# A vision tower with slice attention and experts: patches as the moving operand, the expert bias summed in PSUM, and stores of 96 rows from H

## The chip, the cores and the metric

The kernel runs on 1 core of one Trainium2 chip. The metric is the time of one execution in microseconds on the device, the median of several runs.

## What is computed

128 images of 3 x 224 x 224 are cut into 196 patches of 768 numbers each and embedded in 128 dimensions. A class token is put ahead, four transformer layers and a layer norm follow, a second token goes ahead (198 tokens), then a slice attention, and at the end a mixture of experts that takes one of 16 experts for each image. The parts that the change touches:

```python
patches = x.reshape(B, 3, GRID, P, GRID, P)
patches = patches.transpose(0, 2, 4, 1, 3, 5).reshape(B, NPATCH, 3 * P * P)
tok = patches @ conv_w + conv_b
...
scores = softmax(mean(x, axis=1) @ Wg + bg, axis=-1)
idx = argmax(scores, axis=-1)
gate = take_along_axis(scores, idx[:, None], axis=-1)
y = einsum('bsd,bdo->bso', x, We[idx]) + be[idx][:, None, :]
return gate[:, :, None] * y
...
h = h + _L0_ffn_ref(_layernorm(h, axis=-1), ...)
```

All of it is in float32.

## The kernel before

H holds all tokens in SBUF from the embedding to the last add: 99 partitions, two tiles of 128 columns for each image (the first has patches 0 to 98; the second has patches 99 to 195 in its first 97 rows, then the class token in row R_CLS = 97 and the second token in row R_OUT = 98). The work goes by pairs of images, so by four tiles, and 64 pairs. Each engine has its own program, written out by hand, and they are held together by counting semaphores; the order on an engine is the order of its program, and a wait stops all that stands behind it there. SP issues every DMA.

*Embedding* (L1304 to L1317, 128 images, four patch buffers in U). SP loads the patches of an image, 128 x 6 x 196 numbers or 602,112 bytes, as soon as emb_done frees the buffer. TensorE takes a chunk of patches as the stationary operand and wc as the moving one: six chunks for each of the two tiles, into PSUM bank b. A float32 matmul is two instructions in the trace (two passes), so 24 for an image. VectorE adds the position row and the bias from PSUM into H (L608, L610). ScalarE has nothing to do here.

*Gate* (64 pairs). VectorE takes the statistics of H and keeps mean and inverse deviation (mvall, rall). POOL centres into x1e (L583), ScalarE scales it (L1290), TensorE sums over the tokens with one-column matmuls (L1740). x1e has two buffers. The last sum is followed by a chain that all engines wait for: means, logits, maximum, its index, the gate value (L1044 to L1055), then a one-hot row times the gate, its transpose, the matmul with the 16 bias rows be, and copies (L1057 to L1061). SP stores gate, index and gated bias gbe in HBM, waits for all three, and loads gate and index back in the layout that the experts need (L430 to L435).

*Experts* (64 pairs). VectorE normalises the four tiles of a pair into z (L1069, one buffer). TensorE turns them into PSUM (L1760), ScalarE copies them to zT (L1300, two buffers), TensorE reads the expert's number of each image into a register (value_load, L1767) and multiplies by its weights we (L1769, two matmuls an image, eight passes a pair). TensorE's order is expert(p), turn(p + 1), expert(p + 1). In the meantime SP loads the gated bias of the pair to 99 partitions (GB, L438, two buffers), POOL adds it to H (L592), and VectorE adds gate times PSUM to H into an output buffer OB (L1080, two buffers). SP then stores OB in four DMAs, and a later pair's add waits for them by o_out:

```python
sp.dma_start(dst[2:2 + TT], ob[:, :, 0, :]).then_inc(o_out[b], 16)                       # L446, 99 rows
sp.dma_start(dst[2 + TT:NT], ob[0:R_CLS, :, 1, :]).then_inc(o_out[b], 16)                # L447, 97 rows
sp.dma_start(dst[1:2], ob[R_CLS:R_CLS + 1, :, 1, :]).then_inc(o_out[b], 16)              # L448, 1 row
sp.dma_start(dst[0:1], ob[R_OUT:R_OUT + 1, :, 1, :]).then_inc(o_out[b], 16)              # L449, 1 row
```

A row is 2 x 512 bytes, one for each image. SP's loop is: wait for POOL's add of pair p, load the bias of pair p + 2, wait for VectorE's add of pair p, the four stores.

## Time and profile before

| what | us |
|---|---|
| median of 3 runs | 7222.25 (7220.35 to 7223.32) |
| profiled execution | 7220.73 |
| its span | 7218.9 |
| TensorE matmuls, weight loads | 6506.2 (90%), 5257.3 (73%) |
| VectorE | 5665.5 (78%) |
| ScalarE | 4304.1 (60%) |
| POOL | 2498.2 (35%) |

The span is the time from the first to the last instruction of the profiled execution. A busy time is the union of an engine's instructions; matmuls overlap in the pipeline, so a mean duration of a matmul is longer than the time after which the next one starts. The shares are means over stages that differ much: in the last 380 us the engines are less busy than before, and TensorE's clock is at half.

### The profile page before, as it was taken

Reading aid. Unit: us, or ns where it says so; the run is one execution under the profiler, and the core shown is the slowest. Engines: PE = TensorE matmul, PEld = TensorE weight load, DVE = VectorE, ACT = ScalarE, POOL = GpSimd, SP = SyncE. Lnnn points to the kernel's source line nnn. Section 1 sums busy time; section 2 is a strip of 40 time slices with the busy share of each in tenths; the row PEclk is TensorE's granted clock in tenths of the full one; section 3 lists DMA queues with packets and bytes.
Section 4 is the critical chain, followed back from the end, with each engine's and each line's share of the span. In section 5 each row is a group of like instructions: output and inputs, shape, how many; then the busy total and the mean of one; then the engine's idle time right before and its main releaser. Section 6 shows DMA issues by size and latency. Waiting matters only on the chain.

```text
span 7218.9 us, 212147 instructions
## 1 busy us (share of the span) xinstructions
PE 6506.2 (90%) x62893; PEld 5257.3 (73%) x62894; DVE 5665.5 (78%) x18268; ACT 4304.1 (60%) x8643; POOL 2498.2 (35%) x2251
## 2 busy tenths in 40 slices
PE   8999999998999999899999989999995099998654
PEld 8977777776777777677777767777764078887633
DVE  1288888787888888788888778888877888887543
ACT  0067777666777776677777557777763045554300
POOL 0032222263222226322222542222245744444622
PEclk9999999999999999999999989999998599998555
DMA  6644444203444430344443024444400000000011
GB/s 217 217 127 130 129 130 129 80 0 108 128 131 128 131 100 0 89 131 128 130 129 116 2 68 130 128 130 128 131 6 13 0 0 0 0 0 0 7 52 50
DMA packets 565778, 623.12 MB, mean 86 GB/s; under 512 B 84150, under 2 KB 515814, under 8 KB 565670
## 3 DMA queue, kind: packets, MB, share of 16 engines
q1 hardware_dynamic: 565670, 621.82, 29.0%
q8 instruction: 51, 0.84, 0.0%
q14 instruction: 57, 0.47, 0.0%
HBM read 400.77 MB, written 220.66 MB: 86 GB/s over the span
## 4 chain that ended last, share of the span: by engine, by line
PE 81%; SPq 5%; issue 4%; DVE 4%; ACT 4%; POOL 1%; DMA 1%; DVEq 0%; ACTq 0%; POOLq 0%
PE ps L1390 13%; PE ps L1365 12%; PE ps L1405 12%; PE ps L1542 5%; PE ps L1314 5%; PE ps L1431 3%; PE ps L1551 3%; PE ps L1446 3%; PE ps L1337 3%; SPq L448 3%; PE ps L1330 2%; PE ps L1332 2%; ACT U L1216 2%; PE ps L1594 2%; PE ps L1689 2%
## 5 line engine op out<-in xcount | busy, mean ns | idle before, releaser
L1141 ACT ACTIVATE U<-ps 99x396 f32<-99x396 f32 x4096 | 1992.9, 500 | 746.6 <-PE ps L1390 695.6
L704 DVE TENSOR_REDUCE mx<-ps 99x2 f32<-99x394 f32 x4096 | 2206.4, 563 | 237.3 <-PE ps L1365 206.3
L482 POOL TENSOR_TENSOR rstd<-ve,half 99x4 f32<-99x4 f32 x704 | 721.5, 1025 | 3427.0 <-DVE ve L675 2771.3
L1365 PE MATMUL ps<-QK 96*99 96x198 f32 x8192 | 1576.2, 285 | 11.6 <-DMA QK<-parts_d 7.6
L1390 PE MATMUL ps<-QK 112*99 112x198 f32 x8192 | 1573.7, 284 | 7.7 <-ACT QK L1131 3.7
L1365 PEld LDWEIGHTS ps<-QK 96*99 96x99 f32 x8192 | 1059.5, 168 | 335.6 <-issue 210.8
L1390 PEld LDWEIGHTS ps<-QK 112*99 112x99 f32 x8192 | 1041.8, 166 | 296.6 <-issue 147.3
L1405 PE MATMUL ps<-U 99*32 99x198 f32 (+1 forms) x16384 | 953.8, 339 | 0.5
L1405 PEld LDWEIGHTS ps<-U 99*32 99x32 f32 (+1 forms) x16384 | 392.5, 109 | 215.1 <-ACT U L1141 2.0
L1551 PE MATMUL ps<-w,U 128*99 128x128 f32 x4096 | 489.5, 273 | 0.0
L1551 PEld LDWEIGHTS ps<-w,U 128*99 128x99 f32 x4096 | 457.1, 167 | 1.2 <-issue 0.7
L1542 PE MATMUL ps<-yT,w 128*128 128x396 f32 x1024 | 405.3, 520 | 57.9 <-ACT yT L1208 57.9
L627 DVE BATCH_NORM_STATS2 bnst<-H 99x6 f32 (+1 forms) x1792 | 388.4, 279 | 74.3 <-ACT x1e L1290 49.9
L1131 ACT ACTIVATE QK<-ps 32x792 fp32r<-32x792 f32 x512 | 421.6, 823 | 17.7 <-PE ps L1378 5.2
L1216 ACT ACTIVATE U<-ps,cols 128x396 f32<-128x396 f32 x512 | 288.2, 589 | 164.7 <-PE ps L1542 162.9
L1314 PE MATMUL ps<-wc,U 128*99 128x128 f32 (+1 forms) x3072 | 337.0, 273 | 19.1 <-POOL M L473 19.1
L654 DVE SCALAR_TENSOR_TENSOR parts<-ps,cols,parts 128x396 fp32r<-128x396 f32 x512 | 319.3, 624 | 42.1 <-ACT parts L1110 38.6
L488 POOL TENSOR_TENSOR H<-H,fbrow 99x512 f32 (+1 forms) x256 | 325.4, 1271 | 75.9 <-DVE z L641 64.5
L1314 PEld LDWEIGHTS ps<-wc,U 128*99 128x99 f32 (+1 forms) x3072 | 336.8, 166 | 18.7 <-issue 18.7
L488 POOL TENSOR_TENSOR H<-H,pbrow 99x512 f32 x256 | 328.7, 1284 | 40.0 <-POOL z L498 40.0
L1431 PE MATMUL ps<-ident,oraw 128*99 128x128 f32 x2048 | 325.7, 281 | 2.5 <-ACT oraw L1147 2.5
L641 DVE TENSOR_SCALAR z<-H,mv,rstd 99x128 f32 (+1 forms) x1024 | 285.6, 343 | 44.3 <-PE ps L1534 44.1
(171 smaller groups left out, 11191.5 us busy)
## 6 DMA issues: line engine op xcount, KB each, us to landing
parts_d<-parts SPq DMA_DIRECT2D x256, 792.0 KB, 3.3
QK<-parts_d SPq DMA_DIRECT2D x1536, 99.0 KB, 2.2
QK<-parts_d SPq DMA_DIRECT2D x3072, 49.5 KB, 2.1
U<-in_patches SPq DMA_DIRECT2D x128, 588.0 KB, 3.7
GB<-gbe_d SPq DMA_DIRECT2D x64, 99.0 KB
out_h<-OB SPq DMA_DIRECT2D x64, 99.0 KB
out_h<-OB SPq DMA_DIRECT2D x64, 97.0 KB
out_h<-OB SPq DMA_DIRECT2D x128, 1.0 KB
```

Source lines behind the costliest of these rows:

```text
L482: nc.gpsimd.tensor_tensor(rstd[:, b, :], ve[:, b, :], half[:, :], ALU.pow).then_inc(s_pw, 1)
L488: nc.gpsimd.tensor_tensor(H[:, ds(p * 4, 4), :], H[:, ds(p * 4, 4), :], row[:, :].unsqueeze(1).to_broadcast([TT, 4, DIM]), ALU.add).then_i ...
L704: nc.vector.reduce_max(mx[:, qt, 2 * t:2 * t + 2], bank(S_BANK + u % 2, TT, W2).rearrange("p (e m) -> p e m", e=2)[:, :, 0:VT], AX.X).then ...
L1141: nc.scalar.activation(PT[:, v, :], bank(T_BANK + v % 2, TT, W2), ACT.Exp, scale=SCALE).then_inc(probs_ready, 1)
L1216: nc.scalar.activation(gT[:, b, c, :], bank(2 + c, 128, W2), ACT.Gelu, bias=cols[:, 6 + c:7 + c]).then_inc(mlp_gelu, 1)
L1314: last = nc.tensor.matmul(ps[0:rows, b, t * DIM:(t + 1) * DIM], patch[:, b, c, t * TT:t * TT + rows], wc[:, c, :], start=(c == 0), stop=(c ...
L1365: last = nc.tensor.matmul(ps[0:TT, S_BANK + u % 2, e * NT:(e + 1) * NT], QK[0:96, b, t, 0, jj * NT + qt * TT:jj * NT + (qt + 1) * TT], QK[ ...
L1390: last = nc.tensor.matmul(ps[0:TT, T_BANK + v % 2, e * NT:(e + 1) * NT], QK[0:112, sb_, t, 1 + e, sj * NT + kt * TT:sj * NT + (kt + 1) * T ...
L1405: last = nc.tensor.matmul(ps[32 * i:32 * i + 32, O_BANK, g * NT:(g + 1) * NT], Vx[0:K, vb, 2 * vj + kt, 4 * g + i, :], PT[0:K, 2 * w + i / ...
L1431: last = nc.tensor.transpose(ps[0:TT, R_BANK, (2 * qt + g) * DIM:(2 * qt + g + 1) * DIM], oraw[:, g * NT + qt * TT:g * NT + (qt + 1) * TT] ...
L1542: nc.tensor.matmul(bank(2 + c, 128, W2), w1[:, c * 128:(c + 1) * 128], yT[:, :], start=True, stop=True).then_inc(mlp_hidden, 1)
L1551: last = nc.tensor.matmul(ps[0:TT, 4 + b, t * DIM:(t + 1) * DIM], gT[:, b, c, t * TT:(t + 1) * TT], w2[:, c, :], start=(c == 0), stop=(c = ...
```

## The change

- Embedding: wc becomes the stationary operand and all 196 patches of an image the moving one (6 matmuls, 12 passes), which gives the image with its 128 dimensions on the partitions. ScalarE copies it from PSUM to embT (two buffers, in oraw, which the tower uses later), TensorE turns it in two transposes, one image later, and VectorE adds from PSUM as before. Banks 0 and 1 take the product, 4 and 5 the turned tiles.
- Bias: after the last slice addition SP loads be twice, on two partitions. ScalarE (three ACTIVATEs over 2 x 2048 ahead of its gate loop) and POOL (one sum after its own) split it into a rounded part on one partition and the rest on the other. Each expert begins with an f32r matmul of 2 rows and 256 columns that puts the bias into the accumulator, and the two products are summed onto it. The one-hot row, its transpose, its product with be, gbe, GB and POOL's additions go.
- Experts: VectorE normalises two of the four tiles of a pair, ScalarE the other two, into the two buffers of x1e; turning runs two pairs ahead. VectorE's add writes into H, and there is no OB.
- Stores: two DMAs of 96 rows for each pair, from H; rows 96 to 98 of the first tile and rows 96, 97 and 98 of the second in four DMAs for every eight pairs. No wait for them but the last.

The diff, cut to what is spoken of:

```diff
@@ tiles
+        embT = oraw[:, :].rearrange("p (b t) -> p b t", b=2)
...
+        bias2 = Lw[0:2, :, :, :].rearrange("p b t n -> p (b t n)").rearrange("p (e n) -> p e n", e=NE)
+        biasr = wo2[0:2, :, :, :].rearrange("p a h n -> p (a h) n").bitcast(f32r)
...
+        ones2 = sb("ones2", [2, TT], f32r)
...
-        GB = sb("GB", [TT, 2, 2, DIM])
-        OB = sb("OB", [TT, 2, 4, DIM])
+        zz = x1e[:, :, :, 0:DIM]
+        mrall = sb("mrall", [TT, 2 * IMGS])
@@ block.sync
-            sp.wait_ge(g_dv, 9)
+            sp.wait_ge(sl_added, START + NPAIR)
+            sp.dma_start(bias2, D["be"].unsqueeze(0).to_broadcast([2, NE, DIM])).then_inc(bias_in, 16)
+
+            sp.wait_ge(g_dv, 5)
             sp.dma_start(gate_d.rearrange("a n -> n a"), gate[:, :]).then_inc(g_out, 16)
             sp.dma_start(idx_d.rearrange("a n -> n a"), topi[:, 0:1]).then_inc(g_out, 16)
-            sp.dma_start(gbe_d, gbe[:, :]).then_inc(g_out, 16)
-            sp.wait_ge(g_out, 48)
+            sp.wait_ge(g_out, 32)
...
-            def load_gbe(p, b):
-                sp.dma_start(GB[:, b, :, :], gbe_d[ds(p * 2, 2), :].unsqueeze(0).to_broadcast([TT, 2, DIM])).then_inc(gb_in[b], 16)
...
-            def store(p, b):
+            EVEN = 96
+            RUN = 8
+
+            def store(p):
+
                 sp.wait_ge(exp_added, START + p + 1)
-                ob = OB[:, b, :, :].rearrange("p (i two) d -> p i two d", two=2)
+                hh = H[0:EVEN, ds(p * 4, 4), :].rearrange("p (i two) d -> p i two d", two=2)
                 dst = out[ds(p * 2, 2), :, :].rearrange("i t d -> t i d")
-                sp.dma_start(dst[2:2 + TT], ob[:, :, 0, :]).then_inc(o_out[b], 16)
-                sp.dma_start(dst[2 + TT:NT], ob[0:R_CLS, :, 1, :]).then_inc(o_out[b], 16)
-                sp.dma_start(dst[1:2], ob[R_CLS:R_CLS + 1, :, 1, :]).then_inc(o_out[b], 16)
-                sp.dma_start(dst[0:1], ob[R_OUT:R_OUT + 1, :, 1, :]).then_inc(o_out[b], 16)
...
+                sp.dma_start(dst[2:2 + EVEN], hh[:, :, 0, :]).then_inc(rows_out, 16)
+                sp.dma_start(dst[2 + TT:2 + TT + EVEN], hh[:, :, 1, :]).then_inc(rows_out, 16)
+
+            def store_rest(p0):
+
+                hh = H[:, ds(p0 * 4, 4 * RUN), :].rearrange("p (i two) d -> p i two d", two=2)
+                dst = out[ds(p0 * 2, 2 * RUN), :, :].rearrange("i t d -> t i d")
+                sp.dma_start(dst[2 + EVEN:2 + TT], hh[EVEN:TT, :, 0, :]).then_inc(rest_out, 16)
+                for at, row in ((NT - 1, R_CLS - 1), (1, R_CLS), (0, R_OUT)):
+                    sp.dma_start(dst[at:at + 1], hh[row:row + 1, :, 1, :]).then_inc(rest_out, 16)
+            with sp.Fori(0, NPAIR // RUN) as r:
+                for i in range(RUN):
+                    store(r * RUN + i)
+                store_rest(r * RUN)
@@ block.gpsimd
-                    pool.wait_ge(gb_in[b], 16 * r + 16)
-                    pool.wait_ge(exp_normed, START + p + 1)
-                    for i in range(2):
-                        hh = H[:, ds(p * 4 + 2 * i, 2), :]
-                        last = nc.gpsimd.tensor_tensor(hh, hh, GB[:, b, i:i + 1, :].to_broadcast([TT, 2, DIM]), ALU.add)
-                    last.then_inc(exp_bias_in, 1)
...
+            pool.wait_ge(bias_high, 2)
+            nc.gpsimd.tensor_tensor(biasr, biasr.bitcast(f32), bias2, ALU.add).then_inc(bias_split, 1)
@@ block.vector
-            def renorm(p):
-                dve.wait_ge(exp_normedT, START + p)
-                for t in range(4):
-                    last = nc.vector.tensor_scalar(z[:, t, :], H[:, ds(p * 4 + t, 1), :].rearrange("p a d -> p (a d)"),
+            def renorm(p, b):
+                dve.wait_ge(exp_normedT, START + p - 1)
+                for t in range(2):
+                    last = nc.vector.tensor_scalar(zz[:, b, t, :], H[:, ds(p * 4 + t, 1), :].rearrange("p a d -> p (a d)"),
...
-            def gated(p, b, r):
+            def gated(p, b):
                 dve.wait_ge(exp_out, START + p + 1)
-                dve.wait_ge(exp_bias_in, START + p + 1)
-
-                dve.wait_ge(o_out[b], START + 64 * r)
                 for i in range(2):
+                    hh = H[:, ds(p * 4 + 2 * i, 2), :]
                     last = nc.vector.scalar_tensor_tensor(
...
+                        out=hh, in0=ps[0:TT, 2 + b, 2 * i * DIM:(2 * i + 2) * DIM].rearrange("p (t d) -> p t d", t=2),
+                        scalar=gateb[:, ds(p * 2 + i, 1)], in1=hh, op0=ALU.mult, op1=ALU.add)
                 last.then_inc(exp_added, 1)
@@ block.scalar
+            with act.Fori(0, IMGS // NBUF) as it:
+                for b in range(NBUF):
+                    act.wait_ge(emb_done, it * NBUF + b + 1)
+                    act.wait_ge(emb_turned, START + it * NBUF + b - 1)
+                    nc.scalar.activation(embT[:, b % 2, 0:NPATCH], bank(b % 2, 128, NPATCH), ACT.Identity).then_inc(emb_copied, 1)
...
+            act.wait_ge(bias_in, 16)
+            act.wait_ge(w_pl, 2)
+            nc.scalar.activation(biasr, bias2, ACT.Identity).then_inc(bias_high, 1)
+            act.wait_ge(bias_high, 1)
+            nc.scalar.activation(biasr, biasr.bitcast(f32), ACT.Identity, scale=bpick[:, 1:2])
+            nc.scalar.activation(bias2, bias2, ACT.Identity, scale=bpick[:, 0:1]).then_inc(bias_high, 1)
...
+            def renorm(p, b):
+                act.wait_ge(exp_normedT, START + p - 1)
+                for t in (2, 3):
+                    last = nc.scalar.activation(zz[:, b, t, :], H[:, ds(p * 4 + t, 1), :].rearrange("p a d -> p (a d)"),
+                                                ACT.Identity, bias=mrall[:, ds(p * 4 + t, 1)],
+                                                scale=rall[:, ds(p * 4 + t, 1)])
+                last.then_inc(exp_normed_act, 1)
@@ block.tensor
+            def emb(img, b, k):
+                pe.wait_ge(p_in[b], k)
+
+                pe.wait_ge(emb_copied, START + img - 1)
+                for c in range(KCH):
+                    last = nc.tensor.matmul(bank(b % 2, 128, NPATCH), wc[:, c, :], patch[:, b, c, :],
+                                            start=(c == 0), stop=(c == KCH - 1))
+                last.then_inc(emb_done, 1)
+
+            def emb_turn(img, b):
+                pe.wait_ge(emb_copied, START + img + 1)
+                pe.wait_ge(embedded, START + img - 1)
+                for t, rows in ((0, TT), (1, R_CLS)):
+                    last = nc.tensor.transpose(ps[0:rows, 4 + b % 2, t * DIM:(t + 1) * DIM],
+                                               embT[:, b % 2, t * TT:t * TT + rows], ident[:, :])
+                last.then_inc(emb_turned, 1)
...
-                    for t, rows in ((0, TT), (1, R_CLS)):
-                        for c in range(KCH):
-                            last = nc.tensor.matmul(ps[0:rows, b, t * DIM:(t + 1) * DIM],
-                                                    patch[:, b, c, t * TT:t * TT + rows], wc[:, c, :],
-                                                    start=(c == 0), stop=(c == KCH - 1))
-                    last.then_inc(emb_done, 1)
...
+                    nc.tensor.matmul(ps[0:TT, 2 + b, 2 * i * DIM:(2 * i + 2) * DIM].rearrange("p (t n) -> p t n", t=2),
+                                     ones2[:, :], biasr[:, ds(e, 1), :].to_broadcast([2, 2, DIM]), start=True, stop=False)
                     for t in (2 * i, 2 * i + 1):
                         last = nc.tensor.matmul(ps[0:TT, 2 + b, t * DIM:(t + 1) * DIM], zT[:, b, t * TT:(t + 1) * TT],
...
             turn(0, 0)
+            turn(1, 1)
             with pe.Fori(0, NPAIR // 2 - 1) as r:
                 for b in (0, 1):
                     expert(2 * r + b, b)
-                    turn(2 * r + b + 1, 1 - b)
+                    turn(2 * r + b + 2, b)
```

## Rows read from the trace of the kernel before

**Rows 1.** timeline of the embedding: start us, us, engine, line, work, [idle before]
```profile
28.75 0.29 DVE L608 TENSOR_TENSOR H<-ps,addend 99x128 f32 x1 [2.13 <-PE ps L1314]
...
31.37 0.29 DVE L608 TENSOR_TENSOR H<-ps,addend 99x128 f32 x1 [2.13 <-PE ps L1314]
```

**Rows 2.** stretches, expert stage: engines' busy us (instructions), clock, DMA share, GB/s
```profile
7000.00:7050.00 50.00, 26.41 (x104) 19.96 (x104) 21.64 (x52) 4.00 (x8) 12.32 (x18) 0.50 0.18 54
```

**Rows 3.** chain that ended last, 7100 us to the end, by line
```profile
by line: SPq L448 49.3%; issue 10.7%; SPq L449 10.1%; SPq L438 6.5%; SPq L446 6.3%; SPq L447 4.6%; DMA out_h<-OB 2.7%; SPq L452 0.9%; DVE OB L1080 0.4%; DVEq L37 0.3%; SPq L456 0.3%; DVEq L1078 0.0%
```

**Rows 4.** timeline of the expert stage: stores and the add
```profile
7000.21 0.23 SPq L447 DMA_DIRECT2D out_h<-OB  x1
...
7006.73 3.07 SPq L448 DMA_DIRECT2D out_h<-OB  x1
7007.52 0.87 DVE L1080 SCALAR_TENSOR_TENSOR OB<-ps,gateb,H 99x256 f32<-99x256 f32 x2 [3.51 <-DMA out_h<-OB]
...
7011.97 0.23 SPq L447 DMA_DIRECT2D out_h<-OB  x1
```

**Rows 5.** stretches of 1 us in that stage: us, clock, DMA share, GB/s
```profile
7000.50:7001.50 1.00, 0.50 0.47 139
...
7003.50:7004.50 1.00, 0.50 0.07 22
```

**Rows 6.** timeline of TensorE in the MLP, and L1542's durations
```profile
1453.44 0.83 PE L1542 MATMUL ps<-yT,w 128*128 128x396 f32 x2
...
L1542 PE MATMUL ps<-yT,w x56: 496/497/596, 1449.9 to 1499.6; 128*128 128x396 f32 x56
```

**Rows 7.** page, costliest groups: the tower's transposes of 128 columns
```profile
L1431 PE MATMUL ps<-ident,oraw 128*99 128x128 f32 x2048 | 325.7, 281 | 2.5 <-ACT oraw L1147 2.5
```

**Rows 8.** stretches of the start, first patches loading: last two are share, GB/s
```profile
9.00:11.00 2.00, 0.00 (x0) 0.00 (x0) 0.00 (x0) 0.00 (x0) 0.55 (x2) 1.00 1.00 400
```

**Rows 9.** slice to gate: timeline, and groups of ScalarE in the slice stage
```profile
6647.56 0.69 DVE L984 TENSOR_TENSOR H<-H,ps 99x512 f32<-99x512 f32 x1 [3.71 <-PE ps L1689]
...
6651.91 1.28 ACT L1290 ACTIVATE x1e<-x1e,rstd 99x128 f32<-99x128 f32 x4 [10.97 <-POOL x1e L583]
...
L1271 ACT ACTIVATE Sm<-Sm,nmx 128x128 f32<-128x128 f32 x88 | 34.2, 390 | 47.9 <-DVE nmx L968 47.9
L1255 ACT ACTIVATE Lw<-Lw 99x1024 f32<-99x1024 f32 x23 | 24.3, 1057 | 24.9 <-POOL Lw L559 24.9
```

**Rows 10.** timeline of the chain from gate to experts
```profile
6819.14 0.29 DVE L1057 TENSOR_SCALAR onehot<-iota,topf,gate 128x16 f32<-128x16 f32 x1
...
6821.39 0.33 SPq L430 DMA_DIRECT2D gate_d<-gate  x1
...
6832.98 1.12 DVE L1069 TENSOR_SCALAR z<-H,mvall,rall 99x128 f32<-99x128 f32 x4 [11.62 <-DMA idxrow<-idx_d]
```

**Rows 11.** timeline of two early experts: zT's copy and the weight loads
```profile
6840.24 0.50 ACT L1300 ACTIVATE zT<-ps 128x396 f32<-128x396 f32 x1 [4.38 <-PE ps L1760]
...
6841.65 1.71 PEld L1769 LDWEIGHTS ps<-we,zT 128*99 128x99 f32 x8 [2.12 <-issue]
...
6859.41 0.83 PEld L1769 LDWEIGHTS ps<-we,zT 128*99 128x99 f32 x4 [1.89 <-issue]
...
6860.42 0.83 PEld L1769 LDWEIGHTS ps<-we,zT 128*99 128x99 f32 x4 [0.17 <-issue]
```

**Rows 12.** f32r over 198 columns: timeline of the tower, and L1365's durations
```profile
1001.79 0.35 PE L1365 MATMUL ps<-QK 96*99 96x198 f32 x2
...
L1365 PE MATMUL ps<-QK x10: 253/257/337, 1000.0 to 1004.7; 96*99 96x198 f32 x10
```

**Rows 13.** stretches at the slice stage's end: the clock follows the counts
```profile
6643.90:6647.30 3.40, 3.40 (x16) 3.39 (x16) 0.00 (x0) 0.00 (x0) 0.00 (x0) 0.51 0.00 0
6647.30:6650.60 3.30, 0.22 (x2) 0.00 (x0) 2.71 (x15) 0.00 (x0) 0.75 (x1) 1.00 0.00 0
```

**Rows 14.** timeline of the last issue
```profile
7215.19 0.57 SPq L449 DMA_DIRECT2D out_h<-OB  x1
```

More of the change, by code:

```diff
@@ L167, in vit_slice_moe @@
         idx_d = nc.dram_tensor("idx_d", [1, IMGS], mybir.dt.uint32).ap()
-        gbe_d = nc.dram_tensor("gbe_d", [IMGS, DIM], f32).ap()
         ps = ctx.enter_context(nc.psum_tensor("ps", [128, 8, 512], f32))
@@ L312, in vit_slice_moe @@
         g_in = sem("g_in")
-        gb_in = [sem(f"gb_in{i}") for i in range(2)]
-        o_out = [sem(f"o_out{i}") for i in range(2)]
+        bias_in = sem("bias_in")
+        bias_high = sem("bias_high")
+        bias_split = sem("bias_split")
+        rows_out = sem("rows_out")
+        rest_out = sem("rest_out")
         block = ctx.enter_context(nc.Block())
@@ L448, in store @@
-                sp.dma_start(dst[1:2], ob[R_CLS:R_CLS + 1, :, 1, :]).then_inc(o_out[b], 16)
-                sp.dma_start(dst[0:1], ob[R_OUT:R_OUT + 1, :, 1, :]).then_inc(o_out[b], 16)
-            load_gbe(0, 0)
-            load_gbe(1, 1)
-            with sp.Fori(0, NPAIR // 2 - 1) as r:
-                for b in (0, 1):
-                    p = 2 * r + b
-                    sp.wait_ge(exp_bias_in, START + p + 1)
-                    load_gbe(p + 2, b)
-                    store(p, b)
-            store(NPAIR - 2, 0)
@@ L460, in _ @@
-            store(NPAIR - 1, 1)
-            for b in range(2):
-                sp.wait_ge(o_out[b], START + 64 * (NPAIR // 2))
+                sp.dma_start(dst[2:2 + EVEN], hh[:, :, 0, :]).then_inc(rows_out, 16)
[6 more added lines that the diff above has]
+                    sp.dma_start(dst[at:at + 1], hh[row:row + 1, :, 1, :]).then_inc(rest_out, 16)
@@ L467, in _ @@
             nc.gpsimd.memset(spare[:, :], 0.0)
-            for each in counters + o_out:
+            for each in counters:
                 pool.sem_inc(each, START)
@@ L1041, in _ @@
             keep(NPAIR - 1, 1)
+            dve.wait_ge(gate_kept, START + NPAIR)
+            nc.vector.scalar_tensor_tensor(out=mrall[:, :], in0=mvall[:, :], scalar=-1.0, in1=rall[:, :],
+                                           op0=ALU.mult, op1=ALU.mult)
             dve.wait_ge(g_pe, 1)
@@ L1746, in _ @@
             nc.tensor.matmul(bank(1, IMGS, NE), means[:, :], wg[:, :], start=True, stop=True).then_inc(g_pe, 1)
-            pe.wait_ge(g_dv, 7)
-            nc.tensor.transpose(bank(2, NE, IMGS), onehot[:, :], ident[0:IMGS, 0:IMGS]).then_inc(g_pe, 1)
-            pe.wait_ge(g_dv, 8)
-            nc.tensor.matmul(bank(3, IMGS, DIM), onehotT[:, :], be[:, :], start=True, stop=True).then_inc(g_pe, 1)
-            pe.wait_ge(g_dv, 9)
+            pe.wait_ge(bias_split, 1)
             pe.wait_ge(g_in, 32)
@@ L1757, in turn @@
                 pe.wait_ge(exp_normed, START + p + 1)
+                pe.wait_ge(exp_normed_act, START + p + 1)
                 pe.wait_ge(exp_normedT_in, START + p - 1)
                 for t in range(4):
-                    last = nc.tensor.transpose(ps[:, b, t * TT:(t + 1) * TT], z[:, t, :], ident[0:TT, 0:TT])
+                    last = nc.tensor.transpose(ps[:, b, t * TT:(t + 1) * TT], zz[:, b, t, :], ident[0:TT, 0:TT])
                 last.then_inc(exp_normedT, 1)
```

93 lines of the change are left out of this document (45 added, 48 removed).

## The prediction

> **What bounds the kernel now.** I read the stretch table first, then the chain of waits, then single pairs in the timeline. The change touches four stretches of the 7218.9 us span: the embedding (16 to 352 us), the gate (6648 to 6817), the chain from the gate to the experts (6817 to 6837) and the experts (6837 to the end). The tower and the slice stage between them are untouched.
>
> In the embedding TensorE is busy without a gap. The image's addition on VectorE comes every 2.62 us (28.75, then 31.37) and VectorE sits idle 2.13 us before it, for TensorE [rows 1]. 24 matmul passes of 128 columns in 2.62 us are 0.109 us each.
>
> The experts are different. TensorE is busy about half of a stretch, at a granted clock of 0.50 (its 1.2 GHz level), VectorE 43%, the DMA engines 18% [rows 2]: no engine is full. The chain that ends last lies for 49.3% on the issue of the store at L448, and nearly all the rest on SP [rows 3]. In one pair that one-row store keeps SP's queue for 3.07 us, though it carries 1 KB, and the add on VectorE waits 3.51 us for its output buffer [rows 4]. The period is 5.88 us a pair: the stores at L447 of every second pair are 11.76 us apart (7000.21, 7011.97). Right after the stores are issued the DMAs move 139 GB/s; 3 us later they run at share 0.07 and 22 GB/s [rows 5]. A share of 0.07 is about one engine of sixteen (0.0625). So the tail of each pair is one engine that works off the 97-row store alone: 99,328 bytes at 22 GB/s are 4.5 us, and its part of the 99-row store and the bias load comes on top. SP's queue fills behind it, and that stops the loads of GB and the release of OB.
>
> **Embedding.** Removed per image: 24 passes of 128 columns. Added: 12 passes of 196 columns (six chunks, two passes each), two transposes of 128 columns, one ACT copy. Two passes of 396 columns take 0.83 us with 0.497 us for one, so one starts 0.333 us after the other [rows 6]: 0.84 ns a column, as 0.109 us for 128 is 0.85. 196 columns are 0.166 us, twelve are 1.99 us. A transpose of 128 columns is one pass; its group has 325.7 us for 2048, 0.159 us each with overlap of other work [rows 7]; bounds 0.109 and 0.159, and I take 0.109, because it streams the same 128 columns as the passes of today. Sum 2.21 us an image. I count 128 x (2.62 - 2.21) = 52.5 us, less half a microsecond for the last turn: **-52**. That holds if nothing else is late next. The ACT copy of 196 columns takes less than the 0.50 us of one of 396 (below) and has the whole next image of 1.99 us to hide behind, since TensorE turns image n only after image n+1. VectorE needs two additions of 0.29 us. The loads: at 602,112 bytes in 2.21 us they need 272 GB/s; in the start, with four patches queued, the engines ran at share 1.00 and 400 GB/s [rows 8], which is 1.5 us an image. Hidden, at 0.7 us of slack. If that cover were gone, each 0.1 us of it costs 13 us.
>
> In the trace, then, a transpose is priced by when the next may start, and its duration hides in the pipeline. The Trainium skill (TensorE: Matmul & The Clock Gate, Part 4: PE-mode transpose) speaks against the exchange: about 275 ns for a transpose in a kernel's context. By that figure two would be 0.55 us, an image 2.54 us, and the embedding's gain 10 us instead of 52; the trace agrees with it as a duration only.
>
> **Gate.** New ahead of ACT's first scaling: the bias load, issued once the last slice addition is done, and three ACTIVATEs over 2 x 2048. Today that addition ends at 6648.25 and ACT begins at 6651.91; 1024 elements take 1.057 us, 128 take 0.39 [rows 9], so 2048 come to 1.82 us and three to 5.5. With 2.5 us for the load (estimate; the last store's landing, below, took 3.1) ACT is ready at 6656.3. The gate's buffers are two deep, so all of the delay stays: **+4.5** (bounds 3 and 6). The POOL sum over 2048 comes after its last centring and lies beside the chain to the experts. The extra VectorE product of means is 0.4 us beside TensorE's last sums: nothing.
>
> **Gate to experts.** The one-hot row, its turn, the bias matmul and two copies go: the stores of gate and index can be issued at 6819.1 instead of 6821.39 [rows 10]: **-2.3**. SP's wait behind these stores, the most of the 11.62 us that VectorE then sits idle, I leave as it is, though one of three stores goes.
>
> **Experts.** Gone: the GB loads and POOL's additions, the OB wait, and the 97- and 99-row stores. Each pair issues two 96-row stores from H, and eight pairs share four small ones. Nothing ahead of the store waits for a buffer any more. What is late next?
>
> TensorE's array: the eight passes of an expert have their weights out in 1.71 us [rows 11], so 0.213 us each at the clock of 0.50; a transpose of 99 columns is 99/128 of that, 0.165. The two bias matmuls are f32r over 256 columns. f32r over 198 columns starts every 0.093 us (two in 0.35, one 0.257) at the full clock [rows 12]; 256 columns give 0.11 to 0.12, and 0.22 at half clock. If f32r with two rows ran like f32, they would be double: bounds 0.22 and 0.43; I take 0.22, as its type is that of the nearest row. Sum at half clock: 1.70 + 0.66 + 0.43 = 2.8 us; at full clock 1.4 us.
>
> TensorE's sequencer: each image reads its expert's number into a register. Between the two halves of one expert the weights start 1.01 us apart, with the array idle 0.17 us for issue [rows 11]; the first read costs about 0.9 us (zT is written at 6840.74, the weights start at 6841.65). With three waits, one branch in two pairs and one more address for the bias rows, 0.9 + 1.0 + 0.6 = **2.5 us** a pair. It runs ahead of the array, so the larger of the two numbers counts.
>
> VectorE: two normalisings and two adds. Four normalisings took 1.12 us when POOL was still [rows 10] and two adds 0.87 [rows 4]: 0.56 + 0.87 = 1.43 us. ACT: 0.50 + 2 x 0.39 = 1.3 us. SP: two issues of 0.23 [rows 4] to 0.57 us [rows 14], 1.1 at most, and four more in eight pairs, 0.3. DMA: 384 packets of 512 bytes against today's 594 (two of 198, one of 194, four) at share 0.18 of 5.88 us: 0.7 us. All are below 2.5. Turning is two pairs ahead, so the path from turn over ACT to expert no longer lies in the period.
>
> With the clock free to rise a pair takes 2.5 us, without it 2.8. I take 2.5: in the slice stage's tail, 3.40 us of TensorE work without a gap at clock 0.51 was followed by clock 1.00 [rows 13], and at half clock the new loop leaves the array no gap either. From the first normalising (6832.98 [rows 10]) to the end it is 385.9 us now. New: 3.3 us to the first expert (0.56 normalising, 0.9 turning, 0.9 for the wait and the copy, 0.9 for the read), 63 x 2.5 = 157.5 to the last, then this one, its add, six issues and the landing (the issue of today's last store is over at 7215.76, 3.1 us before the end [rows 14]) 2 + 1 + 3.4 + 3.1 = 9.5. That is 170.3: **-215.6**.
>
> Sum: -52 + 4.5 - 2.3 - 215.6 = -265.4. The span becomes 6953.5; the profiled execution's 7220.73 lies 1.8 above its span and 1.5 under the median, so 6955 us.
>
> **Rivals.**
> *The clock stays at half* through the experts: 63 x 0.3 = +19, 6974 us. For it: the clock was 0.50 in the whole old stage, and a quarter of the new work are transposes. The Trainium skill, in the section named above, says that the full clock does not engage for transpose mode; by that rule this is the case to expect. Against: matmuls are the other three quarters, back to back.
> *The embedding gives little* (transposes dearer, the ACT copy late, the loads late): an image at 2.55 to 2.62 us, +43 to +52, about 7003 us. For it: nothing in the rows but that the loads must run at 272 GB/s where they now run at 230 (602,112 bytes in 2.62 us).
> *A dearer expert*: bias matmuls at 0.43 us (3.2 us a pair at half clock), or one-row stores that block SP for 3 us by themselves. These would be four in eight pairs, 12.3 + 9 us of SP in 20 us, just at the bound. 63 x 0.7 = +44, about 6999 us.
> *Slower: the stores still run on one engine.* If the 22 GB/s is the rate of any store with 512-byte rows and not that of 97 rows, a pair's 196,608 bytes take 8.9 us: 63 x (8.9 - 2.5) is +403 on the forecast, 7358 us. The kernel is slower than before from 6.7 us a pair on. Against it: 139 GB/s with the 99-row store in flight [rows 5]. That a 96-row store spreads over all engines no row shows. By the Trainium skill (DMA: Bandwidth & Descriptors, Why a DMA increments its semaphore by 16 and not by 1) a transfer uses the largest number up to 16 that divides its slowest dimension: 1 for 97 rows, 11 for 99, 16 for 96. The trace agrees with the first by share 0.07.
> That the change leaves the 5.88 us in place through something else that SP waits for is the same rival at a smaller price: 63 x 3.38 = +213, 7168 us.
>
> **How the numbers follow.** Forecast 0.45, half clock 0.28, embedding without gain 0.09, dearer expert 0.12, stores on one engine or SP still bound 0.06. Below the forecast there is room if a pair takes 2.3 us (-13), SP's wait behind two stores is shorter (up to -7), the bias load takes 1 us (-1.5) and the last issues 0.23 us each (-2): 6931. The range 6930 to 7008 takes in the first four cases with these bounds; without the third and fourth it would hold only 0.73. About 0.2%, 14 us, is what a measurement of this kernel can tell from no change: faster 0.96, same 0.01, slower 0.03.
>
> **What would show it.** Right: VectorE's additions in the embedding every 2.2 us; experts every 2.5 us with the clock at 1.00 for most of it, or 2.8 at 0.50; no DMA share of 0.07 in a row; the chain's end on TensorE and its issue, not on SP. Wrong: an issue over 1 us in the new stores, TensorE waiting for ACT in the embedding, or for VectorE at the turns.

## The result and the profile after

The changed kernel takes **7025.79 us** (median of 4 runs, 7024.72 to 7026.92) where the kernel before, run beside it, takes 7221.99 us. The ratio is 0.9728, with a 95% interval of 0.9712 to 0.9745. The forecast was 6955 us with a range up to 7008: the direction holds, the time lies 70.8 us above the forecast and outside the range.

Cut by stages, from the last addition of the embedding, the last slice addition, the gate's reciprocal and the first normalising of the experts (places in us on the axis of each trace):

| stage | before | after | difference | forecast |
|---|---|---|---|---|
| start to the end of the embedding | 356.7 | 305.5 | -51.3 | -52 |
| tower and slice attention | 6291.5 | 6279.4 | -12.1 | 0 |
| gate, to the reciprocal | 170.7 | 176.0 | +5.3 | +4.5 |
| reciprocal to the first normalising | 14.0 | 12.0 | -2.0 | -2.3 |
| experts, to the end | 386.0 | 251.4 | -134.6 | -215.6 |

So the whole miss, and 10 us more that the tower hides, sits in the last stage: a pair takes 3.77 us there, not 2.5, and 63 x 1.27 is 80 us.

Timeline of the embedding after (start, us, engine, line, work), which answers to [rows 1]:

```profile
102.73 2.16 PE L1329 MATMUL ps<-U,wc 128*128 128x196 f32 x12
...
103.07 0.29 DVE L604 TENSOR_TENSOR H<-ps,addend 99x128 f32 x1 [1.72 <-PE ps L1337]
...
104.72 0.38 PE L1337 MATMUL ps<-ident,oraw 128*99 128x128 f32 x2
...
105.00 0.34 ACT L1094 ACTIVATE oraw<-ps 128x196 f32<-128x196 f32 x1 [0.60 <-PE ps L1329]
105.26 0.29 DVE L604 TENSOR_TENSOR H<-ps,addend 99x128 f32 x1 [1.70 <-PE ps L1337]
```

The additions are 2.19 us apart here, and 2.20 from the first image to the last (25.68 to 305.00 us in 127 steps). The twelve passes start at 102.73, the turns at 104.72: 1.99 us for the passes and 0.22 for both turns, each term as forecast. ScalarE's copy takes 0.34 us.

Stretches of the experts and of the embedding after: busy us of PE, PEld, DVE, ACT and POOL (instructions), granted clock, DMA share, GB/s. The first answers to [rows 2]:

```profile
6800.00:6850.00 50.00, 50.00 (x187) 37.31 (x186) 19.16 (x54) 17.08 (x41) 0.00 (x0) 0.50 0.21 53
...
100.00:150.00 50.00, 50.00 (x319) 50.00 (x318) 11.23 (x46) 15.41 (x29) 0.00 (x0) 1.00 0.85 272
```

The loads run at 272 GB/s beside TensorE, as they must. In the experts TensorE now shows busy without a gap, at a clock of 0.50 to the end. Its matmuls overlap in the pipeline, so a busy share of one does not say that the array has work at every moment. Stretches of 1 us, answering to [rows 5]:

```profile
6884.00:6885.00 1.00, 1.00 (x4) 0.72 (x4) 0.00 (x0) 0.00 (x0) 0.00 (x0) 0.50 0.61 150
...
6886.00:6887.00 1.00, 1.00 (x5) 0.54 (x4) 1.00 (x4) 0.53 (x2) 0.00 (x0) 0.50 0.00 0
```

A pair's two stores leave in under 2 us, at 150 GB/s in this stretch, and then the DMAs rest; the tail at share 0.07 has gone. The chain of waits over the last 244 us answers to [rows 3]: SP is no longer in it.

```profile
by line: PE ps L1797 57.0%; PE ps L1794 23.7%; PE ps L1786 16.6%; DVE H L1071 0.2%; DVEq L37 0.2%; issue 0.0%
```

L1794 is the bias matmul, L1797 the expert, L1786 the turn. 128 small bias matmuls hold 23.7% of a chain in which the forecast gave them 0.43 of 2.8 us, and that at half clock. Timeline of one pair (answers to [rows 4]):

```profile
6880.27 0.23 PEld L1794 LDWEIGHTS ps<-wo,ones 2*99 2x99 f32 x1 [0.27 <-issue]
6880.27 0.53 PE L1794 MATMUL ps<-wo,ones 2*99 x1
6880.73 0.83 PEld L1797 LDWEIGHTS ps<-we,zT 128*99 128x99 f32 x4 [0.22 <-issue]
6880.73 1.17 PE L1797 MATMUL ps<-we,zT 128*99 x4
6881.48 0.77 PEld L1786 LDWEIGHTS ps<-ident,x1e 99*128 99x128 f32 x4
6881.69 0.87 PE L1786 MATMUL ps<-ident,x1e 99*128 99x99 f32 x4
6882.17 0.88 DVE L1071 SCALAR_TENSOR_TENSOR H<-ps,gateb,H 99x256 f32 x2 [2.41 <-PE ps L1797]
6882.49 0.24 PEld L1794 LDWEIGHTS ps<-wo,ones 2*99 2x99 f32 x1 [0.24 <-issue]
6882.49 0.53 PE L1794 MATMUL ps<-wo,ones 2*99 x1
...
6884.06 0.23 PEld L1794 LDWEIGHTS ps<-wo,ones 2*99 2x99 f32 x1 [0.27 <-issue]
```

The reader is to see where a weight load starts. At L1786 it starts 0.21 us ahead of its matmul, while the pass before still runs; so the overlap works. At L1794, and at the first L1797 behind it, load and matmul start in the same moment (6880.27, 6880.73): the load could not run ahead. Elsewhere a pass of 128 columns starts 0.213 us after the last one and a turn 0.165 us. Here the bias starts 0.35 us after an expert's pass or 0.30 after a turn (0.14 more), the expert 0.46 us after the bias, and its four passes last 0.96 us instead of 0.85 (0.11 more: the second pass, too, starts late). 0.14 + 0.46 + 0.11 = 0.71 us for one bias matmul, 1.42 for a pair, and with 8 x 0.213 + 4 x 0.165 = 2.36 us that is the 3.79 us from 6880.27 to 6884.06.

Gate: ScalarE's timeline after the last slice addition, which ends at 6584.93 (answers to [rows 9]):

```profile
6586.97 1.91 ACT L1283 ACTIVATE wo<-Lw 2x2048 fp32r<-2x2048 f32 x1 [9.23 <-DMA Lw<-in_be]
...
6592.71 2.43 ACT L1291 ACTIVATE x1e<-x1e,rstd 99x128 f32<-99x128 f32 x8
```

The load took 2.0 us and the three ACTIVATEs 5.7 (from 6586.97 to 6592.71), so the first scaling begins 7.8 us after the addition instead of 3.7: +4.1.

### The profile page after: what moved, and what is told of

It is laid out like the page before. It is cut to its first block, busy times and chain, and to the rows that moved or that the text cites. A ratio compares the mean times of both kernels' runs of the same rounds, so it can differ in the third digit from the quotient of the medians.

```text
span 7024.3 us, 209837 instructions
## 1 busy us (share of the span) xinstructions
PE 6493.5 (92%) x61738; PEld 5234.2 (75%) x61739; DVE 5600.3 (80%) x18137; ACT 4444.2 (63%) x8934; POOL 2415.7 (34%) x2127
## 4 chain that ended last, share of the span: by engine, by line
PE 86%; DVE 4%; ACT 4%; issue 3%; POOL 1%; DMA 1%; DVEq 0%; SPq 0%; ACTq 0%; POOLq 0%
PE ps L1421 13%; PE ps L1396 13%; PE ps L1436 12%; PE ps L1573 5%; PE ps L1329 4%; PE ps L1462 3%; PE ps L1582 3%; PE ps L1477 3%; PE ps L1368 3%; PE ps L1361 3%; PE ps L1363 3%; PE ps L1797 2%; ACT U L1211 2%; PE ps L1720 2%; PE ps L1625 2%
## 5 line engine op out<-in xcount | busy, mean ns | idle before, releaser
L1477 PE MATMUL ps<-wpj,onT 128*99 128x128 f32 x2048 | 309.6, 273 | 1.7 <-ACT onT L1148 1.7
L1573 PEld LDWEIGHTS ps<-yT,w 128*128 128x128 f32 x1024 | 177.0, 193 | 160.4 <-issue 78.3
```

Source lines behind the costliest of these rows:

```text
L1477: last = nc.tensor.matmul(ps[0:TT, R_BANK, qt * DIM:(qt + 1) * DIM], onT[:, qt * TT:(qt + 1) * TT], wpj[:, :], start=True, stop=True)
L1573: nc.tensor.matmul(bank(2 + c, 128, W2), w1[:, c * 128:(c + 1) * 128], yT[:, :], start=True, stop=True).then_inc(mlp_hidden, 1)
```

## The experiments

**The theory** after the trace of the changed kernel: a matmul of two rows stops the overlap of weight loads with passes on both of its sides, and the loop that contains it stays at half clock. Rivals: the f32r type, or the change of type, makes the gaps; the clock is a relic of the gate stage that a burst of work would end; the stage is held by something other than the bias. In the diffs `...` stands for what is left out. Each run is compared with the kernel before on its own chip.

**No bias matmul.** The bias is left out.

```diff
-   nc.tensor.matmul(ps[...], ones2[:, :], biasr[:, ds(e, 1), :].to_broadcast([2, 2, DIM]), start=True, stop=False)
    ... matmul(..., zT ..., we[...], start=False, stop=t == 2 * i + 1)
+                                    start=True,  stop=True)
```

> The changed kernel without the two bias matmuls of each pair; the bias is left out of the result. Theory A (the bias matmuls themselves cost 0.71 us each at the half clock, 1.42 us a pair, of which streaming is 0.43 and the rest the changes between f32r and float32): the period of the experts falls from 3.79 to 2.4 or 2.5 us, where the sequencer's reads begin to show, and the time to 6937 to 6945 us. Theory B (the sequencer's register reads set the 3.79 us): the period stays above 3.6, 7015 us or more. Theory C (only the clock is at fault, a bias matmul costs 0.22): 3.79 - 0.43 = 3.36, 6998 us, with the clock still at 0.50.

Measured: 6941.20 us, ratio 0.9608 (0.9580 to 0.9636), 2.45 us a pair.

```profile
6850.00:6900.00 50.00, 35.04 (x243) 27.55 (x242) 29.57 (x82) 25.92 (x62) 0.00 (x0) 0.97 0.32 81
```

Without it the loop runs at a clock of 0.97 in this stretch (0.90 in the one before), TensorE idles for over a quarter of the time, and the pair is at the 2.5 us forecast. The 128 bias matmuls account for 84.6 us of the time, about the miss of this stage.

**The bias matmul in f32**: same two rows, both operands f32 (two passes).

```diff
-   ones2[:, :], biasr[:, ds(e, 1), :]
+   ones2[:, :].bitcast(f32), bias2[:, ds(e, 1), :]
```

> The changed kernel with the bias matmul in float32 instead of f32r (the same two rows and 256 columns, now two passes). Theory A, with the loss at the changes of type: two passes of 0.43 us and no change of type, a period of 2 x (0.85 + 0.85) + 0.66 = 4.07 us, 7043 us. Rival (the extra 0.28 us beside the streaming comes with any two-row matmul, not with the type): 4.6 us, 7077 us. If a float32 pass cost no more than the f32r one with its changes, 3.8 us, 7025.

Measured: 7109.91 us, ratio 0.9841 (0.9813 to 0.9870), 5.05 us a pair, clock 0.50. That is above both expectations (4.07 and 4.6 us).

```profile
6880.65 1.17 PE L1794 MATMUL ps<-Lw,ones 2*99 x2
6881.74 1.17 PE L1797 MATMUL ps<-we,zT 128*99 x4
6882.85 1.17 PE L1794 MATMUL ps<-Lw,ones 2*99 x2
```

The gaps did not go with the type: a bias matmul and four expert passes take 2.20 us here (6880.65 to 6882.85), of which the columns are 2 x 0.43 + 4 x 0.213 = 1.71. The other 0.50 us is what was lost with f32r too (0.71 less 0.21 for its columns). So the theory of the type falls, and a second two-row pass behind the first adds only its columns. The expectations fell short because they left out a part of these 0.50 us: the first all of it, the rival 0.22.

**Both bias matmuls together** ahead of the four expert matmuls.

```diff
+   es = [pe.value_load(...) for i in range(2)]
+   for i in range(2):
+       nc.tensor.matmul(... ones2, biasr[:, ds(es[i], 1), :] ..., start=i == 0, stop=False)
    for i in range(2):
-       e = pe.value_load(...)
-       nc.tensor.matmul(... ones2, biasr ...)
```

> The changed kernel with both register reads and both bias matmuls of a pair ahead of its eight expert passes, so that the type changes once a pair instead of twice. Theory A (a pair of changes costs 0.28 us): period 3.79 - 0.28 = 3.5 us, 7007 us. Rival (the cost belongs to each bias matmul): 3.79, 7026. Theory B (the sequencer): both reads now stand ahead of the first matmul, so it gets worse, above 7026.

Measured: 6997.09 us, ratio 0.9685 (0.9657 to 0.9713), 3.29 us a pair.

```profile
6880.76 0.87 PE L1786 MATMUL ps<-ident,x1e 99*128 99x99 f32 x4
6881.56 0.74 PE L1794 MATMUL ps<-wo,ones 2*99 x2
6882.23 2.03 PE L1799 MATMUL ps<-we,zT 128*99 x8
```

Each pair now changes to two-row work and back once instead of twice, and with that 0.48 us go from it, 28.7 us in all, more than the 0.28 us of the expectation. Together with the run before, this puts the loss at the change from 128 or 99 rows to two and back, about 0.25 us for each change at half clock, and not at each two-row pass. The clock stays at 0.50.

**A burst ahead of the experts**: 14 matmuls of 512 columns that nobody reads.

```diff
+   for k in range(14):
+       nc.tensor.matmul(bank(5, 128, 512), ident[:, :], we[:, 0:4, :]..., start=True, stop=True)
    pe.wait_ge(bias_split, 1)
```

> The changed kernel with 14 float32 matmuls of 128 x 512 into an unused PSUM bank while TensorE waits for the gate value to come back, so that its clock is at 1.00 when the experts begin. Theory C (the loop would hold the full clock, it only never gets there): the experts run at 1.00 with a period near 2.5 us, 6945 us. Theory A (the loop's own mix lets the clock fall or never raise it): it goes back to 0.50 within the first pairs and the time is that of the changed kernel, 7024 to 7030 us.

Measured: 7023.65 us, ratio 0.9722 (0.9694 to 0.9750). Stretches ahead of the experts, which begin at 6776.4, and in them:

```profile
6765.00:6776.00 11.00, 9.52 (x29) 4.22 (x27) 1.74 (x6) 1.30 (x4) 0.00 (x0) 1.00 0.02 5
6780.00:6830.00 50.00, 50.00 (x186) 37.52 (x186) 19.20 (x54) 17.28 (x42) 0.00 (x0) 0.50 0.21 53
```

The burst raised the clock, and it was lost within the loop's first pair. This run alone does not show that the loop's own work took it: between the burst and the first expert TensorE sits idle for 0.44 and 1.45 us, waiting for its sequencer and for ScalarE's copy; the expert starts at 6776.40, and the clock falls between 6777 and 6778. That the half clock is not just left over from the gate is shown by the run without the bias matmul and by the next one: they enter the loop at 0.50 too, and leave it.

**The bias matmul over 128 rows.** The bias stands in two rows of a tile whose other 126 rows are zero, and the ones fill 128 rows.

```diff
-   ones2 = sb("ones2", [2, TT], f32r)
+   ones2 = sb("ones2", [128, TT], f32r)
+   biasF = sb("biasF", [128, NE, DIM], f32r)          # zero but for rows 0 and 1
-   ones2[:, :], biasr[:, ds(e, 1), :].to_broadcast([2, 2, DIM])
+   ones2[:, :], biasF[:, ds(e, 1), :].to_broadcast([128, 2, DIM])
```

> The changed kernel with the f32r bias matmul over 128 rows, of which 126 are zero in the moving operand: the same type changes, the same columns, another number of rows. Theory D (a matmul of two rows keeps its neighbours' weight loads from overlapping, and it keeps TensorE's clock at half): no gaps around it, so 2.8 us a pair at the half clock, and the clock rises as it did without the bias matmuls, which brings 2.5 us and 6945 us. Theory A (the changes between f32r and float32 cost the time): the period stays near 3.8 at the half clock, 7025 us.

Measured: 6958.60 us, ratio 0.9626 (0.9598 to 0.9654), 2.69 us a pair.

```profile
6800.00:6850.00 50.00, 35.25 (x257) 28.21 (x257) 26.83 (x75) 23.87 (x57) 0.00 (x0) 1.00 0.31 77
```

Its timeline:

```profile
6883.06 0.16 PEld L1796 LDWEIGHTS ps<-biasF,ones 128*99 128x99 f32 x1 [0.43 <-issue]
6883.06 0.36 PE L1796 MATMUL ps<-biasF,ones 128*99 x1 [0.22 <-issue]
6883.15 0.49 PEld L1799 LDWEIGHTS ps<-we,zT 128*99 128x99 f32 x4
...
6883.26 0.60 PE L1799 MATMUL ps<-we,zT 128*99 x4
```

The same instruction with the same columns, and both effects are gone: the expert's weights load at 6883.15, 0.11 us ahead of their pass, and the clock is 1.00. The period lies 0.2 us above the expected 2.5. The matmul is not free either: the run without it is 17 us faster.

The stage begins at half clock here as well, and its first two pairs show the loop without the gaps before the clock rises:

```profile
6773.23 0.53 PE L1796 MATMUL ps<-biasF,ones 128*99 x1 [1.16 <-ACT zT L1311]
...
6776.04 0.51 PE L1796 MATMUL ps<-biasF,ones 128*99 x1
...
6778.86 0.53 PE L1796 MATMUL ps<-biasF,ones 128*99 x1
...
6775.00:6779.00 4.00, 4.00 (x23) 3.98 (x22) 1.65 (x5) 1.26 (x3) 0.00 (x0) 0.50 0.19 47
```

(The first three lines are from the timeline, each the first bias matmul of a pair; the last is a stretch.) A pair takes 2.81 us at a clock of 0.50, no more than the 2.8 us that its columns add up to, where the changed kernel takes 3.77. This version beats both kernels, 67 us under the changed one by their medians.

**64 rows** in the same way.

```diff
-   ones2 = sb("ones2", [128, TT], f32r)
+   ones2 = sb("ones2", [64, TT], f32r)                # biasF, to_broadcast likewise
```

> The bias matmul over 64 rows, 62 of them zero, instead of 2 in the changed kernel and 128 in the earlier run; the bias rows stand in a tile of 64 partitions. Theory A (any use of less than the array's whole height breaks the overlap of a weight load with the pass before it): gaps and half clock as with two rows, 3.77 us a pair, 7026 us. Theory B (few busy rows do it, 64 are enough): the passes start 0.11 us apart at the full clock, 2.7 us a pair, 6958 us.

Measured: 7024.52 us, ratio 0.9723 (0.9710 to 0.9736), 3.77 us a pair, clock 0.50.

```profile
6880.66 0.37 PE L1788 MATMUL ps<-ident,x1e 99*128 99x99 f32 x1
6880.96 0.53 PE L1796 MATMUL ps<-biasF,ones 64*99 x1
6881.42 1.17 PE L1799 MATMUL ps<-we,zT 128*99 x4
```

0.30 us before the bias, 0.46 behind it: two rows and 64 rows cost the same, 128 rows no more than their columns. The turns, of 99 rows, overlap in every run. The border lies above 64 rows, and below 99 if the turns may stand for other matmuls of 99 rows. Why it lies there, no run shows.

**The indices read ahead of the waits**, on the version with 128 rows.

```diff
+   es = [pe.value_load(...) for i in range(2)]
    pe.wait_ge(exp_normedT_in, START + p + 1)
    pe.wait_ge(exp_added, START + p - 1)
    for i in range(2):
-       e = pe.value_load(...)
+       e = es[i]
```

> The run with the bias over 128 rows (126 of them zero), and both expert indices of a pair are read before the waits on the copies and on the add, instead of each ahead of its own bias matmul. Theory: in the run with 128 rows TensorE's sequencer sets the period, since each register read (about 0.85 us from the wait to the bias matmul) comes behind the wait of its pair; with both read ahead of it one of them is hidden, 2.4 us a pair instead of 2.69, 6940 us. Rival (the reads only move, the sequencer has as much to do in each pair): 2.69 us, 6958 us.

Measured: 6956.72 us, ratio 0.9630 (0.9617 to 0.9643), 2.71 us a pair: no gain that can be told. The idle time only moved, from two places in the pair (0.85 and 0.43 us ahead of the weights) to one:

```profile
6884.32 0.16 PEld L1797 LDWEIGHTS ps<-biasF,ones 128*99 128x99 f32 x1 [1.08 <-issue]
6884.85 0.17 PEld L1797 LDWEIGHTS ps<-biasF,ones 128*99 128x99 f32 x1
```

**The slab path instead of the bias matmul**: the changed kernel with GB, gbe and POOL's additions of the kernel before.

```diff
-   nc.tensor.matmul(... ones2, biasr ...)             # with its split on ScalarE and POOL
+   load_gbe(p0 + i + 2, i % 2)                        # SP
+   nc.gpsimd.tensor_tensor(hh, hh, GB[:, b, i:i + 1, :]..., ALU.add)   # POOL, twice a pair
```

> The changed kernel with the bias as before (one-hot row, gated bias in HBM, GB loads, POOL's addition, now behind both normalisings) and no bias matmul: embedding, stores, order of turns and ScalarE's half of the normalising as changed. Period near the 2.45 us of the run without bias matmuls, the chain to the experts 2.2 us longer, the gate 4.5 us shorter: 6939 us. Rival: POOL's additions slow VectorE (four normalisings took 1.6 to 1.8 us beside them, 1.12 alone) and the add waits for POOL: 2.8 us a pair, 6961 us.

Measured: 6965.58 us, ratio 0.9636 (0.9608 to 0.9664), 2.86 us a pair at a mean clock of 0.84, POOL waiting for the load of GB in 31 of 35 pairs (6850 to 6950 us); that is close to the rival. With everything else of the change in place, the old bias path is 60 us faster than the new one by the medians.

**The stores alone** on the kernel before (add into H, stores of 96 rows, GB kept).

```diff
-   sp.dma_start(dst[2:2 + TT], ob[:, :, 0, :]) ... four stores from OB
+   sp.dma_start(dst[2:2 + EVEN], hh[:, :, 0, :]).then_inc(rows_out, 16)
+   sp.dma_start(dst[2 + TT:2 + TT + EVEN], hh[:, :, 1, :]).then_inc(rows_out, 16)
```

> The kernel before with the add into H and the stores of 96 rows alone; the bias still comes through GB and POOL, one pair is turned ahead. Theory F (the single-engine store of 97 rows set the 5.88 us): the period falls to the 4.3 us of the first pairs of the kernel before, where the path turn, copy, register read, expert is in series; 63 x 1.55 = -98, 7126 us. Rival (something else in SP's loop, the GB loads on fewer engines): the period stays above 5.5, 7195 us or more.

Measured: 7124.98 us, ratio 0.9856 (0.9828 to 0.9885), 4.34 us a pair. SP's timeline:

```profile
7003.08 0.33 SPq L438 DMA_DIRECT2D GB<-gbe_d  x1
7006.39 0.32 SPq L449 DMA_DIRECT2D out_h<-H  x1
```

No issue holds SP for 3 us, and SP has 3.0 us of idle time between the load and the next store: what holds the pair at 4.34 us is not SP any more. The clock stays at 0.50 in this run, though its loop has no matmul of few rows.

**The old stores in the changed kernel**: 99, 97, 1 and 1 rows a pair, from H, no buffer to wait for.

```diff
+   sp.dma_start(dst[2:2 + TT], hh[:, :, 0, :])                  # 99 rows
+   sp.dma_start(dst[2 + TT:NT], hh[0:R_CLS, :, 1, :])           # 97 rows
+   sp.dma_start(dst[1:2], ...); sp.dma_start(dst[0:1], ...)     # 1 row each
```

> The changed kernel with the stores of before: each pair stored as one transfer of 99 rows, one of 97 rows and two of one row, from H. Theory A (a transfer of 97 rows goes through one DMA engine, as in the kernel before, and that sets a period of 5.9 us however fast TensorE is): 63 pairs at 5.9 instead of 3.77 us, +134 us, about 7160 us. Rival (the 5.9 us of before were made by the store together with the slab loads on POOL's queue, which are gone here): about 5.5 us a pair or less, 7135 us. No effect (TensorE's 3.77 us hide it): 7026 us.

Measured: 7140.29 us, ratio 0.9883 (0.9868 to 0.9898). TensorE runs as in the changed kernel (3.77 us a pair), and VectorE begins its last add at 7017.6; the stores need until 7141. SP's timeline, and stretches of 1 us in which no compute engine works any more:

```profile
6966.18 0.24 SPq L445 DMA_DIRECT2D out_h<-H  x1
6966.63 3.12 SPq L446 DMA_DIRECT2D out_h<-H  x1
...
6971.81 0.24 SPq L445 DMA_DIRECT2D out_h<-H  x1
```

```profile
7060.00:7061.00 1.00, 0.00 (x0) 0.00 (x0) 0.00 (x0) 0.00 (x0) 0.00 (x0) 0.50 0.07 22
7061.00:7062.00 1.00, 0.00 (x0) 0.00 (x0) 0.00 (x0) 0.00 (x0) 0.00 (x0) 0.50 0.40 112
```

The 97-row store (L445) is issued every 5.63 us whatever the compute engines do, and most of a period passes at a share of 0.07 and 22 GB/s. The four stores of a pair bound it by themselves; the loads of GB (which SP issues, not POOL as the expectation has it) added at most the 0.25 us up to the period of before. That the 97-row store is the one of the four is argued from the share of 0.07, not tried alone. The time lies nearer to the rival's 7135 us than to 7160.

**The embedding alone** on the kernel before.

```diff
+   nc.tensor.matmul(bank(b % 2, 128, NPATCH), wc[:, c, :], patch[:, b, c, :], ...)
+   nc.scalar.activation(embT[:, b % 2, 0:NPATCH], bank(b % 2, 128, NPATCH), ACT.Identity)
+   nc.tensor.transpose(ps[0:rows, 4 + b % 2, ...], embT[...], ident[:, :])
```

> The kernel before with the new embedding alone. If the embedding gives its 51 us and nothing else: 7171 us. In the changed kernel the tower and the slice stage, which the change does not touch, were 12 us shorter as well; if that comes with the embedding, 7159 us and the same shorter phases of the clock in the tower.

Measured: 7161.09 us, ratio 0.9906 (0.9877 to 0.9935). By the trace the embedding ends 51.5 us earlier, and tower and slice attention take 6281.8 instead of 6291.5 us. With the stores alone they take 6291.5. So the tower's gain comes with the embedding's change, and the time lies at the second of the two expectations.

**Five extra transposes** between embedding and tower, nobody reads them.

```diff
    emb_turn(IMGS - 1, NBUF - 1)
+   for _ in range(5):
+       nc.tensor.transpose(ps[0:TT, 7, 0:DIM], ident[:, 0:TT], ident[:, :])
```

> The changed kernel with five extra transposes of the identity on TensorE between the embedding and the tower, whose result nobody reads, so that every later TensorE instruction stands five places further on. Theory A (the 12 us that the tower lost in the changed kernel hang on where its loops stand in TensorE's instruction stream): the last embedding add to the last slice add takes 6291 us again or another value more than 2 us off 6279, about 7038 us. Theory B (they hang on something else that the embedding change brings, its timing or tile use): 6279 us again, 7026 us.

Measured: 7024.09 us, ratio 0.9724 (0.9711 to 0.9738); tower and slice attention 6276.0 us. By the letter that is more than 2 us off 6279, but my bound was too narrow: the eleven kernels that have the new embedding and no extra transposes spread from 6276.2 to 6281.8. The 12 us did not come back, and the run says no more than that.

## Why the prediction was wrong

**What bounds the kernel** held: the 97-row store on one engine was the end of each pair. Without it (and with the add in H) the kernel before takes 1.5 us less a pair, 4.34 for 5.86; put back into the changed kernel it makes the stores 5.63 us a pair. The chain's end moved from SP to TensorE as foreseen. By the Trainium skill (DMA: Bandwidth & Descriptors, Why a DMA increments its semaphore by 16 and not by 1) 97 rows use one engine and 96 rows sixteen; the traces agree, with a share of 0.07 for the first and, for the second, one that comes up to 0.96 (6884.3 to 6884.5 us of the changed kernel).

**Embedding** held term by term (-51.3 for -52). A turn costs 0.11 us, what its columns take; the 275 ns that the Trainium skill gives a transpose is again a duration here and not a price.

**Gate** was short by 0.8 us. The load took 2.0 us for 2.5 and the ACTIVATEs 5.7 for 5.5. ACT's delay was +4.1 for +4.5; the other 1.2 us came from a place that was costed at nothing, "the extra VectorE product of means is 0.4 us": it took 4.61 us beside POOL's sum, and the means wait behind it (the lines stand under the last heading).

**Gate to experts** held (-2.0 for -2.3).

**Experts** is the step that failed, in three terms.
First, the bias matmul. It was priced by its columns, "256 columns give 0.22 at half clock", with 0.43 us as the upper bound; it costs 0.71 us an image. The nearest row was chosen by type and columns ([rows 12], 96 rows), and the number of rows, 2 against 96, was not asked about. 8 passes, 4 turns and two bias matmuls come to 3.79 us, not to 2.8.
Second, the clock. "At half clock the new loop leaves the array no gap either", so the clock would rise. TensorE shows busy for 50.00 of 50 us and gets 0.50, while the version with 128 rows shows 35 of 50 and gets 1.00. The shown busy time did not decide, and it hid gaps: of the 3.77 us of a pair only 2.8 are accounted for by columns. Of the loops with the changed order of work, those with a matmul of 2 or 64 rows stay at 0.50 (two rows, 64 rows, f32, joined), and those without leave it (1.00 with 128 rows, 0.90 to 0.97 in the stretches shown for no bias matmul, 0.84 on the slab path). It is no rule for other loops: the kernel before and the stores alone have no such matmul and stay at 0.50, with TensorE busy 26 and 31 of 50 us. Whether the few rows or the gaps around them keep the clock down is not shown either, as every run with the one has the other. The rival of the half clock was right about the clock, but for another reason than transposes: four of fourteen passes are turns in the run at 1.00 as well. Its price, 0.3 us a pair, rested on the same bias term. The Trainium skill (TensorE: Matmul & The Clock Gate, Part 4: PE-mode transpose) says that the full clock does not engage for transpose mode; in the mix of the loop with 128 rows, four turns to ten other passes, the clock was 1.00.
Third, the sequencer: 2.5 us was right without the bias (2.45) and 0.2 us short with it (2.69). This is 12 us, hidden in the changed kernel behind the array. That the 2.69 us are the sequencer's is argued from TensorE's idle time, put down to issue, and from the run with the reads ahead.
The rival "a dearer expert" named the right part with too small an upper end: 3.2 us a pair and 6999 us. Of the miss of 81 us in this stage, 63 x (3.77 - 2.69) = 68 us are the small matmul with the clock that it costs, and 63 x 0.19 = 12 the sequencer. The first pairs of the run with 128 rows part the two effects, as they run at half clock without the gaps, 2.81 us a pair: the gaps are 63 x (3.77 - 2.81) = 60 us, and the clock alone, against the sequencer's 2.69, is 8.
Last, the sum's final step: the two offsets that it names give 6953.5 + 1.8 + 1.5 = 6957 us, not 6955. That changes nothing of the above.

**Tower**: -12.1 us where I had written "untouched". The repeated reciprocal of the first layer shows it; before and after:

```profile
L729 DVE RECIPROCAL rec<-ps x128: 256/258/259, 404.1 to 1396.0; 99x16 f32<-99x16 f32 x128
```

```profile
L726 DVE RECIPROCAL rec<-ps x128: 256/258/259, 353.4 to 1342.9; 99x16 f32<-99x16 f32 x128
```

The same 128 instructions span 991.9 us before and 992.2 with the stores alone, but 989.5 after and 989.3 with the embedding alone, with equal durations of each instruction. The difference is spread evenly over them. Its cause stays open.

## What to carry to other kernels

Price a small matmul by how it sits between its neighbours, not only by its columns: with 2 or 64 rows between passes of 128 rows it cost three times its columns, and filling it up with zero rows to 128 took the price down to its columns and gave this loop the full clock. Where it can't be filled up, put such matmuls together, so that the rows change less often. When a nearest row stands in for an operation that the trace does not show, compare rows, columns, type and neighbours, and let the range carry each that differs. A store's row count can decide how many DMA engines it gets: look for a DMA share near one sixteenth.
